# One key block of 128 per head in chunked linear attention, and values placed by one ScalarE copy

### Which function is being tuned?

```python
q, k, v = silu(x @ Wq), silu(x @ Wk), x @ Wv          # split in 16 heads of 8
q, k = lrpe(q, theta), lrpe(k, theta)                 # 16 features: t*cos, t*sin
mask = jnp.tril(jnp.ones((n, n)))
energy = jnp.einsum('bhnd,bhmd->bhnm', q, k) * mask   # key m <= query n
out = jnp.einsum('bhnm,bhmd->bhnd', energy, v)
out = (out @ Wo) * sigmoid(x @ G1 @ G2)               # then a layernorm
```

### What was edited?

The blocks of 32 keys become one block of 128 keys per head. A product of `energy` now takes one head's 128 keys against all 128 queries: 16 products of 128 columns a chunk, where there were 32 of 128 to 32 columns. The masked energies have 512 columns a group, where they had 320, and the mask is one triangle of 128x128 that all 16 heads share. The output product has 16 matmuls a chunk as before, each of 128 columns. The values no longer change partitions, only columns, so a copy on ScalarE (`place_values`) puts the four heads of each group into their columns of `vmask`, and the store to device memory and the loads from it are gone.

```diff
-KB, KW = 4, P // 4
-BLOCKS = sum(P - KW * j for j in range(KB))
+KB, KW, VW = 1, P, P // R
+BLOCKS = R * P
...
-    put("causal", np.concatenate([p % KW <= n[:, :P - KW * j] for j in range(KB)], axis=1))
+    put("causal", p <= n)
...
-            def load_vmask(b, c):
-
-                wait(sp, v_kept[c], 16 * (b + 1))
-                for r in range(R):
-                    sp.dma_start(vmask[c][KW * r:KW * (r + 1), :, KW * r:KW * (r + 1)],
-                                 at(kept_v, CH * b + c)[:, KW * r:KW * (r + 1)].rearrange("(j m) w -> m j w", m=KW)
-                                 ).then_inc(vmask_loaded[c], 16)
...
-                for j in range(KB):
+                for r in range(R):
                     for g in range(G):
                         rows = slice(32 * g, 32 * g + 32)
-                        for a in range(2):
-                            mm = pe.matmul(bank[g][64 * a:64 * a + 64, span(j)],
-                                           km[c % 2][rows, a, j, :, :].rearrange("p x m -> p (x m)"),
-                                           roped[c][rows, 2 * a, KW * j:P], start=True, stop=True)
+                        mm = pe.matmul(bank[g][:, span(r)], km[c % 2][rows, r // 2, 0, r % 2, :],
+                                       roped[c][rows, 2 * (r // 2), :], start=True, stop=True)
...
-                wait(pe, vmask_loaded[c], 16 * R * (b + 1))
+                wait(pe, values_placed, CH * b + c + 1)
...
-                for j in range(KB):
+                for r in range(R):
                     for g in range(G):
-                        mm = pe.matmul(O_BANK[32 * g:32 * g + 32, KW * j:P], vmask[c][:, j, g:D:G],
-                                       energy_of(c % 2)[:, g, span(j)], start=(c == 0 and j == 0), stop=(j == KB - 1),
+                        mm = pe.matmul(O_BANK[32 * g:32 * g + 32, 0:P], vmask[c][:, r, g:D:G],
+                                       energy_of(c % 2)[:, g, span(r)], start=(c == 0 and r == 0), stop=(r == R - 1),
                                        skip_group_check=True)
...
-                wait(act, v_kept[c], 16 * b)
+
+                wait(act, o_done, CH * b + c - 2)
...
-                act.wait_ge(vg_ready, CH * b + c + 1)
-                act.dma_start(at(kept_v, CH * b + c), v_sb[c][:]).then_inc(v_kept[c], 16)
+
+            def place_values(b, c):
+                m = CH * b + c
+                wait(act, vg_ready, m + 1)
+                wait(act, o_done, m - 3)
+                op = act.copy(vmask[c][:].rearrange("p r (q w) -> p (r q) w", q=R)[:, 0:R * R:R + 1, :],
+                              v_sb[c][:].rearrange("p (r w) -> p r w", r=R))
+                op.then_inc(values_placed, 1)
...
                         if not (last and c > 0):
                             silus(b + (c + LAG) // CH, (c + LAG) % CH)
+                        if not (last and c > 1):
+                            place_values(b + (c + 2) // CH, (c + 2) % CH)
...
                 for g in range(0, G, 2):
-                    dve.tensor_tensor(energy_of(c)[:, g:g + 2, :], e_banks[:, g:g + 2, 0:BLOCKS],
-                                      const("causal").unsqueeze(1).broadcast_to([P, 2, BLOCKS]), ALU.mult
+                    dve.tensor_tensor(energy_sb[c][:].rearrange("p (h w) -> p h w", w=P)[:, R * g:R * (g + 2), :],
+                                      e_banks[:, g:g + 2, :].rearrange("p g (r n) -> p (g r) n", r=R),
+                                      const("causal").unsqueeze(1).broadcast_to([P, 2 * R, P]), ALU.mult
                                       ).then_inc(energy_ready, 1)
```

More of the change, by code:

```diff
@@ L78 @@
 _at = 0
-for _name, _width in (("ident", P), ("minus_half", 1), ("causal", BLOCKS), ("before", P), ("ones", P), ("pos", S), ("pairmask", 2), ("phase", 1), ("turn_from", 1), ("blockdiag", 2 * P), ("slot", SLOT_TILES), ("expert", E),
+for _name, _width in (("ident", P), ("minus_half", 1), ("causal", P), ("before", P), ("ones", P), ("pos", S), ("pairmask", 2), ("phase", 1), ("turn_from", 1), ("blockdiag", 2 * P), ("slot", SLOT_TILES), ("expert", E),
                       ("pad", PT), ("pad_row", PT * PR), ("result", NT)):
@@ L144, in build @@
     kept_T = nc.dram_tensor("kept_T", (B, P, S), F32, kind="Internal").ap()
-    kept_v = nc.dram_tensor("kept_v", (NT, P, D), F32, kind="Internal").ap()
     x_t = x.rearrange("b (c p) d -> b p c d", p=P)
@@ L204, in build @@
         v_sb = [sb(f"v_sb{c}", [P, D]) for c in range(SLOTS_B)]
-        vmask = [sb(f"vmask{c}", [P, KB, D]) for c in range(SLOTS_B)]
+        vmask = [sb(f"vmask{c}", [P, R, D]) for c in range(SLOTS_B)]
         roped = [sb(f"roped{c}", [P, 4, P]) for c in range(SLOTS_B)]
@@ L276, in build @@
         xnT_kept = sems("xnT_kept0 xnT_kept1 xnT_kept2 xnT_kept3")
-        xt_loaded, v_kept, vmask_loaded = (
-            sems(f"{name}0 {name}1 {name}2 {name}3") for name in ("xt_loaded", "v_kept", "vmask_loaded"))
+        xt_loaded = sems("xt_loaded0 xt_loaded1 xt_loaded2 xt_loaded3")
+        values_placed = sem("values_placed")
         step = sem("step")
@@ L367, in _ @@
                     load_xt(1, 1)
-                    sp.wait_ge(vmask_zeroed, SLOTS_B)
-                    load_vmask(0, 0)
             for j in range(4):
@@ L375, in stage_b @@
                 for c in range(CH):
-                    if not (last and c == CH - 1):
-                        load_vmask(b + (c + 1) // CH, (c + 1) % CH)
                     if not (last or known(b, B - 2) and c >= 2):
@@ L560, in build, with span @@
         PROJ = O_BANK[:, P:P + D]
-        BLOCK_AT = [sum(P - KW * i for i in range(j)) for j in range(KB + 1)]
         def energy_of(u):
             return energy_sb[u][:].rearrange("p (g w) -> p g w", g=G)
-        def span(j):
-            return slice(BLOCK_AT[j], BLOCK_AT[j + 1])
+        def span(r):
+            return slice(r * P, (r + 1) * P)
         @block.tensor
@@ L852, in _ @@
             read_counts(0, 1)
+            act.wait_ge(vmask_zeroed, SLOTS_B)
+            place_values(0, 0)
             act.preload_act_table(ACT.Exp)
@@ L856, in _ @@
             act.preload_act_table(ACT.Silu)
+            place_values(0, 1)
             def attention():
```

### Where does the old version spend its time?

One profiled execution on the slowest core, in us unless ns is written; L12 is line 12 of the kernel. 1 busy time (PEld: TensorE's weight loads), 2 busy tenths in 40 slices (PEclk: granted clock), 3 DMA queues, 4 the chain that ended last, 5 costly groups with the idle time before them and its releaser, 6 DMA issues.

```text
span 1061.3 us, 30610 instructions
## 1 busy us (share of the span) xinstructions
PE 747.3 (70%) x10929; PEld 672.1 (63%) x10929; DVE 473.6 (45%) x1500; ACT 369.2 (35%) x992; POOL 470.6 (44%) x586
## 2 busy tenths in 40 slices
PE   5976100001210599999999989999999999999900
PEld 4764000000000499999999878999999989999900
DVE  7893000000000266666666734454545444454356
ACT  5942000000000255555555534444444444444400
POOL 5326777767777100000000056566655655656510
PEclk9977555555555699999999999999999999999955
DMA  7412111111111021211121276787878777777589
GB/s 217 152 49 90 53 60 40 53 50 43 45 53 53 25 46 44 45 44 45 44 45 44 46 257 225 247 259 256 258 246 260 253 234 251 253 236 258 188 278 362
DMA packets 138483, 151.39 MB, mean 143 GB/s; under 512 B 50576, under 2 KB 115232, under 8 KB 138448
## 3 DMA queue, kind: packets, MB, share of 16 engines
q1 hardware_dynamic: 116304, 119.58, 36.8%
q0 software_dynamic: 12928, 27.17, 7.1%
q10 hardware_dynamic: 9216, 4.20, 1.4%
HBM read 111.16 MB, written 39.73 MB: 142 GB/s over the span
## 4 chain that ended last, share of the span: by engine, by line
PE 60%; issue 23%; DVE 7%; DMA 5%; another core or an unknown queue 2%; ACT 1%; SPq 1%; POOL 0%; DVEq 0%; ACTq 0%; POOLq 0%
PE bank L740 15%; PE e_banks L729 8%; PE bank L729 7%; PE e_banks L611 6%; PE bank L596 6%; PE bank L688 5%; DMA big<-y_rows 3%; PE bank L683 3%; PE bank L695 3%; PE bank L601 3%; PE bank L671 2%; PE e_banks L718 2%; PE bank L619 1%; DVE stat L929 1%
## 5 line engine op out<-in xcount | busy, mean ns | idle before, releaser
L551 POOL DMA_INDIRECT y_rows<-route_buf,result_at x203 | 198.2, 976 | 58.1 <-issue 54.9
L538 POOL DMA_INDIRECT rows_sorted<-big,pos_slot x192 | 185.3, 965 | 63.3 <-issue 60.4
L740 PEld LDWEIGHTS bank<-ring_w_all,energy_sb 128*128 128x128 f32 x1624 | 197.0, 192 | 7.5 <-ACT energy_sb L891 2.9
L740 PE MATMUL bank<-ring_w_all,energy_sb 128*128 128x128 f32 x1624 | 200.0, 275 | 1.5 <-ACT energy_sb L891 1.5
L1093 DVE TENSOR_TENSOR energy_sb<-e_banks,cst 128x640 f32<-128x640 f32 x128 | 99.5, 819 | 176.6 <-remote 140.9
L611 PE MATMUL e_banks<-roped,km 32*64 32x128 f32 (+3 forms) x4096 | 77.9, 255 | 101.5 <-issue 99.8
L611 PEld LDWEIGHTS e_banks<-roped,km 32*64 32x64 f32 x4096 | 67.1, 135 | 112.3 <-issue 102.4
L467 POOL TENSOR_TENSOR out_rstd<-out_rstd,cst 128x64 f32<-128x64 f32 x1 | 10.6, 10562 | 271.1 <-DVE out_rstd L1210 271.1
L891 ACT ACTIVATE energy_sb<-e_banks,ring_w_all 128x256 f32<-128x256 f32 (+1 forms) x228 | 92.0, 468 | 109.4 <-PE e_banks L729 97.8
L891 ACT ACTIVATE energy_sb<-bank,ring_w_all 128x256 f32<-128x256 f32 (+1 forms) x224 | 83.1, 434 | 106.8 <-PE bank L729 77.2
L688 PE MATMUL bank<-energy_sb,vmask 128*32 128x128 f32 (+3 forms) x2048 | 61.5, 242 | 71.1 <-issue 71.0
(11 more groups left out here) (133 smaller groups left out, 1009.6 us busy)
## 6 DMA issues: line engine op xcount, KB each, us to landing
ring_w_all<-experts SPq DMA_DIRECT2D x113, 578.0 KB
big<-y_rows SPq DMA_DIRECT2D x16, 768.0 KB, 8.2
route_buf<-rows_sorted SPq DMA_DIRECT2D x90, 130.0 KB
ring_w_all<-x SPq DMA_DIRECT2D x16, 256.0 KB, 3.3
kept_T<-ring_w_all SPq DMA_DIRECT2D x16, 256.0 KB, 2.1
xt<-kept_T SPq DMA_DIRECT2D x64, 64.0 KB, 1.9
kept_v<-v_sb ACTq DMA_DIRECT2D x64, 64.0 KB, 1.6
vmask<-kept_v SPq DMA_DIRECT2D x256, 16.0 KB, 1.6
```

What stands on the lines that cost most here:

```text
L538: pool.indirect_dma_start(rows_sorted, bass.IndirectOffsetOnAxis(pos_slot[:, k, t:t + 1], 0), big_rows[:, t, :], None).then_inc(scattered, 16)
L551: pool.indirect_dma_start(y_rows, bass.IndirectOffsetOnAxis(result_at[j][:, c:c + 1], 0), ring_y[j][:, c, :], None).then_inc(y_stored[j], 16)
L740: mm = pe.matmul(bank[6 + j % 2][:, c * D:(c + 1) * D], hid[j % 2][:, f, c * P:(c + 1) * P], ring_w[j][:, W_DOWN + f * D:W_DOWN + (f + 1) ...
```

### How long did it take before?

| what | before |
|---|---|
| median of 3 runs | 1061.78 us (1058.02 to 1062.52) |
| the profiled execution's own time | 1063.13 us |
| its span | 1061.3 us |
| TensorE matmul busy | 747.3 us (70%) |
| TensorE weight load busy (overlaps) | 672.1 us (63%) |
| VectorE busy | 473.6 us (45%) |
| ScalarE busy | 369.2 us (35%) |
| GpSimd busy | 470.6 us (44%) |
| energy product L611, matmul busy | 77.9 us |
| output product L688, matmul busy | 61.5 us |
| mask L1093, busy | 99.5 us |

### What did the forecast say?

The prediction took TensorE to bound the attention; output and energy products netted +0.25 us a chunk (+0.15 to +0.35), times 58, +14 us: 1075 us, range 1064 to 1094; faster 0.08, same 0.12, slower 0.80.

### Did it help?

New time over old: 1.0264, so slower.

The changed kernel is slower: 1088.67 us (1083.44 to 1099.94, 10 runs) beside 1061.61 us (1057.55 to 1068.85, 10 runs) for the kernel before. The ratio is 1.0264, 95% interval 1.0223 to 1.0305; it is that of the means without the run of 1099.94 us, which was in a slower state than the others. The profiled execution's span is 1084.5 us, 23.2 more than before.

A forecast was written before the change was run, and what follows sets the result against it.

The forecast's parts named there:

- Which engine sets the time: Attention, 440 to 480 us: TensorE bounds the kernel, its matmuls busy 40.00 of 40 us, VectorE 27.24, ScalarE 21.07.
- The output product: TensorE, each chunk: 512 columns instead of 320 a column group, from 0.59 to 0.85 to 0.91 us, plus 0.29.
- The energy product: TensorE, each chunk: limited by instruction count at 15 ns a record; from 0.95 to 0.85 to 1.0 us with 32 records.
- The strongest way to a faster kernel: Energy product's time goes with its instructions, to 0.48 us: -0.18 us a chunk, 1051 us; any faster result given 0.08.
- The way to a much slower kernel: Energy product's four row groups run only partly side by side: 0.6 us more a chunk, about 1110 us; no own chance.
- VectorE and ScalarE: Each chunk: VectorE 0.8 us more, about 4.0 of 4.7, behind TensorE; ScalarE gains a 0.3 us copy, loses a store.
- What was expected to come back at the scatters: 100 to 350 us, during GpSimd's scatters: 64 fewer matmul and weight-load records a chunk give back about 1.5 us.

### Why was the prediction right about the direction and wrong about the size?

**Main cause.** The changed kernel is 2.6% slower (1061.61 to 1088.67 us) because TensorE, which is busy without a gap through the attention, has more work in each chunk: the output product takes 0.28 us more and the energy product 0.15 us more, together 0.43 us, and 58 × 0.43 = 24.9 us. Cut back to columns as before, the output product gave back 0.279 us a chunk; with the energy product cut in queries and keys as well, the chunk fell to 4.248 us, below the 4.453 of the kernel before, and the time to 0.9925 of it. The 24.9 us are most of the 27.1 between the medians; the smaller terms are told under the scatters below.

**Which engine sets the time: right.** The prediction took the attention as bound by TensorE, since its matmuls were busy for 40.00 of 40 us. That held in the changed kernel and in every run with a part of the work left out.

**The output product: right.** The step was 512 columns a column group where there were 320, so 0.85 to 0.91 us where there were 0.59. Measured: 0.87 in a chunk that has a product with the state ahead of it, 0.91 in the mean (18.8% of the 160 us from 400 to 560 us, over 33 chunks). This step alone gave the forecast its direction.

**The energy product: mis-sized, and this is the step that failed.** The prediction read 0.95 us for 64 records as 15 ns a record, and expected 0.85 to 1.0 us once half the records were gone. Its sum of +0.25 us a chunk, with 0.29 for the output product, leaves 0.04 us less for this one. Measured: 1.10 us, 0.15 more. The difference of 0.19 us is 11 us over 58 chunks, most of the 14 us between the 1075 us forecast and the 1088.67 measured. Two things were wrong.

- *What limits it.* The starts of the records show eight rounds in both kernels: a round is one record in each tile of the array, eight tiles of 64 key columns before, four of 128 after. A round of 128 queries takes 109 to 112 ns with eight tiles or with four, so half the records saved no rounds. What the change did was to widen the later rounds: before, rounds had 128, 96, 64 and 32 queries. The loads of the keys keep a pace of their own: with 128 keys the loads of two rounds start 108 to 112 ns apart, also where the queries were cut; with 64 keys they come down to 55 to 59 ns. With fewer queries alone the product took 1.02 us, with 64 keys alone 1.03, and with both 0.75. Each limit stood right behind the other. The reading of "15 ns a record" was an average over two different halves: the four wide rounds of the kernel before took 0.436 us with their lead-in, and the four narrow ones 0.37 us, though with four tiles of 64 keys, half the records, the same narrow widths took 0.165 us. Only the narrow half was short of something other than columns; what that was, no run here shows.
- *What comes ahead of it.* Eight rounds of 0.11 us are 0.89, and the product took 0.21 more; the prediction added columns and left this term out. About half of it stands in the first round, which takes 0.215 us where the others take 0.11. That goes with the keys of a load: with 64 keys, in the kernel before and in the run with half the keys, the first round takes 0.16 us. The loads of the second round start 108 ns behind those of the first with 128 keys and 55 ns behind with 64, which is the same difference. The rest of the 0.21 us was not taken apart.

By the records, the 0.15 us that the change added are 0.053 in the first round, 0.046 in the later rounds, and 0.052 in the last record, which streams 128 queries instead of 32 (270 ns instead of 218, as the profile models its end).

The Trainium skill, "TensorEngine Tiling (Array Packing)", Key Properties, says that a change of the tiling mode drains TensorE. The traces fit that: the projection over the full array takes 1.09 us right behind the energy product and 0.89 us behind the transposes, which use the full array too; they don't tell a drain from a weight load that nothing hides. The Trainium skill, "TensorE: Matmul & The Clock Gate", Step-by-step, says that the time of a weight load goes with its columns and not with its rows. The traces agree: the loads of 32 rows had their rounds 55 ns apart with 64 columns and 109 ns apart with 128, and a load of 128 columns has a record of 186 ns with 32 rows and 192 ns with 128 rows.

**The strongest way to a faster kernel: out.** It was that the energy product's time goes with its instructions and falls to 0.48 us. It has half the records and takes 0.15 us longer.

**The way to a much slower kernel: out too.** It was that the four row groups run only partly side by side, for 0.6 us more a chunk. The records of the four groups start 7 ns apart in a round of 112 ns.

**VectorE and ScalarE: right.** The mask was sized at 1.22 us and took 1.219. With the mask cut to its old 640 elements a chunk stayed at 4.883 us, so the longer mask costs a chunk nothing. VectorE was busy for 30.36 of 40 us, 3.7 us a chunk of 4.88, below the 4.0 of 4.7 expected. The copy of the values took 0.29 us and the store and loads were gone, and with TensorE's work cut the chunk went below the time of before, so neither shows in it.

**What was expected to come back at the scatters: in part, and not in size.** 1.5 us were expected from fewer records while GpSimd scatters. In the two profiled executions 58 chunks were left after the scatters instead of 59, one chunk of about 4.5 us. The six runs with a part left out also had 58, so it seems to come with the change (seven traces against one); that the fewer records did it was not tried. Another 3.4 us were lost ahead of the scatters' end. In those six runs the first scatter of rows came between 90.5 and 103.2 us (89.7 before, 92.5 after the change), so the 3.4 us are not put down to the change. The 23.2 us of the two profiled executions are these 3.4 and 19.9 in the attention behind the scatters: 24.9 less one chunk, to 0.6 us.

### What carries over to other kernels?

Before merging small matmuls, count rounds, not instructions. With four tiles side by side in the array a round here went by the longer of its stream (109 ns for 128 queries) and its load (112 ns for 128 keys), so half the records bought nothing while the number of rounds stayed at eight. A mean time per record is no cost of a record: split it by the shapes that the rows list, and add the lead-in of the first round (0.215 us instead of 0.11 here). Skipping the masked part of a causal block saved 0.28 us of 0.87 in the output product; wider blocks give that back.

### What did the runs show of the hardware that was not expected?

In the energy product two limits had almost the same size, so that removing either gave 0.07 to 0.08 us and removing both gave 0.35 (1.10 to 0.75 us): an experiment that takes away one suspect and changes little has not cleared it. And eight tiles of 32x64 ran a round of 128 or 96 queries as fast as four tiles did (109 and 82 ns), but rounds of 64 and 32 queries at only 66 to 128 ns, where four tiles with 64 keys took 31 to 58.
